# The last batch of each stage written into a tile of the next stage, whose store is waited for one stage later

**Profiler page.** How to read it: one execution, slowest core, us unless ns; L and a number is a source line. 1 busy time by engine, 2 the same in 40 slices (tenths; PEclk the granted TensorE clock), 3 DMA queues, 4 the chain that set the end, 5 groups by cost and what they waited for, 6 DMA issues and landing times. The chain is left out here.

```text
span 4164.3 us, 60620 instructions
## 1 busy us (share of the span) xinstructions
PE 3688.5 (89%) x17520; PEld 2214.7 (53%) x17520; DVE 2371.9 (57%) x6484; ACT 1794.2 (43%) x4090; POOL 1670.5 (40%) x1891
## 2 busy tenths in 40 slices
PE   6999999999869999899899989868999999658995
PEld 3556655565535555555455555534555555345664
DVE  6677777677555564233556633426666666355556
ACT  2445544445435555211455541114555555303444
POOL 2343434333366675001666632321222221265664
PEclk9999999999889999999999999978999999859997
DMA  6555765566211111354011121123222222048994
GB/s 105 71 77 65 96 83 79 68 86 81 50 53 36 40 50 53 137 198 173 26 41 50 38 76 51 61 64 75 62 59 67 62 52 53 24 142 291 311 296 132
DMA packets 224948, 378.27 MB, mean 91 GB/s; under 512 B 39212, under 2 KB 156401, under 8 KB 218321
## 3 DMA queue, kind: packets, MB, share of 16 engines
q1 hardware_dynamic: 208832, 352.04, 36.0%
q0 software_dynamic: 6480, 17.77, 1.1%
q10 hardware_dynamic: 9408, 5.78, 0.5%
HBM read 170.16 MB, written 85.26 MB: 61 GB/s over the span
## 5 line engine op out<-in xcount | busy, mean ns | idle before, releaser
L758 DVE CUSTOM_DVE_ANT_0 a_ps<-a_ps,a_mask 128x128 f32<-128x128 f32 (+3 forms) x1024 | 479.9, 513 | 197.7 <-PE a_ps L513 179.7
L368 POOL TENSOR_SCALAR_AFFINE_SELECT a_probs_c<-a_probs_c 128x256 f32<-128x256 f32 (+1 forms) x384 | 188.1, 506 | 669.8 <-ACT a_probs_c L663 669.1
L2479 ACT ACTIVATE c_probsT<-c_ps 128x512 f32<-128x512 f32 x512 | 298.8, 601 | 332.8 <-PE c_ps L2301 323.7
L2618 DVE TENSOR_REDUCE c_neg_max<-c_ps 128x1 f32<-128x512 f32 x512 | 337.1, 684 | 155.8 <-PE c_ps L2289 154.4
L663 ACT ACTIVATE a_probs_c<-a_ps 128x512 f32<-128x512 f32 x640 | 345.1, 602 | 102.1 <-PE a_ps L531 70.0
L513 PE MATMUL a_ps<-a_packed_qk 65*128 65x128 f32 (+3 forms) x1024 | 339.5, 375 | 46.8 <-DVE a_maxima L758 26.8
L1094 POOL TENSOR_TENSOR w_probs<-w_probs,w_inv 128x1024 f32<-128x1024 f32 x128 | 242.5, 1895 | 334.6 <-DVE w_inv L1457 334.6
L549 PE MATMUL a_ps<-a_probs_c,a_v 128*64 128x512 f32 (+3 forms) x2048 | 320.1, 457 | 1.0 <-POOL a_probs_c L368 0.8
L531 PE MATMUL a_ps<-a_packed_qk 67*128 67x512 f32 (+3 forms) x1024 | 289.1, 345 | 1.9 <-DMA a_packed_qk<-a_max_half 1.8
L1349 ACT ACTIVATE w_probs<-w_ps_s,w_neg_max 128x256 f32<-128x256 f32 x512 | 236.3, 479 | 67.3 <-DVE w_neg_max L1452 66.6
L2289 PE MATMUL c_ps<-c_packed_qk 68*128 68x512 f32 x512 | 254.2, 501 | 11.6 <-DVE c_neg_max L2618 7.2
(11 more groups left out here) (347 smaller groups left out, 8060.8 us busy)
## 6 DMA issues: line engine op xcount, KB each, us to landing
a_packed_qk<-a_halves SPq DMA_DIRECT2D x512, 128.0 KB, 4.5
d_w<-in_L_ffn_second SPq DMA_DIRECT2D x71, 516.0 KB, 5.1
d_w<-in_L_ffn_first SPq DMA_DIRECT2D x71, 512.0 KB
rows_dram<-f_zeros SPq DMA_DIRECT2D x8, 4128.0 KB
c_packed_qk<-c_halves SPq DMA_DIRECT2D x256, 128.0 KB, 2.3
w_v<-w_v_next SPq DMA_DIRECT2D x16, 1024.0 KB, 4.6
d_rows<-rows_dram SPq DMA_DIRECT2D x71, 129.0 KB
y_dram<-w_out SPq DMA_DIRECT2D x16, 512.0 KB, 3.3
```

The lines of the kernel that those rows point to most:

```text
L758: last = nc.vector.tensor_tensor_reduce(tile, tile, mask[:, (NT - 1 - i) * P:], 1.0, -3e38, ALU.add, ALU.max, accum_out=maxima_of[:, hd // ...
L2479: nc.scalar.activation(probsT[:, q % 2, r, :], ps_again[u % 2][:, :], ACT.Exp).then_inc(exp_done.sem, 1)
L2618: nc.vector.tensor_reduce(neg_max[:, g % 2, 0, s % GS:s % GS + 1], bank("s", s)[:, :], AX.X, ALU.max, negate=True).then_inc(max_ready.sem, 1)
```

**Starting point.**

| | before |
|---|---|
| median of 3 runs | 4143.86 us (4141.88 to 4153.07) |
| profiled execution, its own time | 4166.02 us |
| span of its trace | 4164.3 us |
| mean granted TensorE clock | 0.945 |
| PE busy | 3688.5 us (89%) |
| DVE busy | 2371.9 us (57%) |
| ACT busy | 1794.2 us (43%) |
| POOL (GpSimd) busy | 1670.5 us (40%) |
| DMA | 378.27 MB, mean 91 GB/s |

**Reference program.**

```python
def reference(...):
    x = L0_attn_X                                  # (8, 512, 256) fp32
    x = x + _layernorm(_L0_attn_ref(_layernorm(x), ...))
    x = x + _layernorm(_L0_ffn_ref(_layernorm(x), ...))
    x = x + _layernorm(_L1_attn_ref(_layernorm(x), ...))
    x = x + _layernorm(_L1_ffn_ref(_layernorm(x), ...))
    return x

def _L0_ffn_ref(x, ...):                           # twice: window attention, then gated FFN
    for l in range(2):
        x = _layer(x, ...)
    return x

def _layer(x, wqkv, qs, ksc, wo, lg, lb, w1, b1, w2, b2):
    ...
    x = x + o @ wo                                 # end of window_attention
    ...
    x = x + h @ w2 + b2                            # end of gated_ffn
    return x

def _L1_attn_ref(x, ...):
    x = x + _token_diffusion(_layernorm(x, ...), ...) * gamma1
    x = x + _channel_diffusion(_layernorm(x, ...), ...) * gamma2
    return x

def _L1_ffn_ref(x, gate_w, w1, b1, ln1_g, ln1_b, w2, b2, ln_g, ln_b):
    ...
    out = jnp.einsum('ted,te->td', y, combine)     # two of eight experts for each row
    out = _ln(out + xf, ln_g, ln_b)
    return out.reshape(shape)
```

**Modification.** Stages f0, w1, f1, c and d get a tile `handed` (and all but d a semaphore `arrived`), allocated before their predecessor runs. The predecessor computes its last batch into that tile instead of its own output tile. For w0, f0, w1 and f1 the store to HBM starts from that tile and increments the next stage's `arrived`, and the stage ends without waiting for it: the next stage waits for `arrived` later (window attention after its batch 0 on SyncE, FFN before its batch 1 on SyncE, diffusion attention at the start of GpSimd's work and before batch 0 on SyncE). Diffusion attention doesn't store its last batch at all: the mixture uses the tile as its x[7], and loads one batch less. The seam from a to w0 stays as it was. Diffusion attention uses its `handed` tile as `y` afterwards.

```diff
@@ window_attention
+    if layer:
+        handed, arrived = sb("handed", [P, NT, D]), signal("arrived", 16)
+        own.handed, own.arrived = handed, arrived
...
             body(0, (0, 1), True)
+            if layer:
+                sp.wait_ge(arrived.sem, 16)
             with sp.Fori(1, B - 2) as b:
...
             sp.wait_ge(stored.sem, 16 * B)
             following.ahead_sync(sp)
-            store(B)
-            sp.wait_ge(stored.sem, 16 * (B + 1))
+            standing_wait(sp, y_ready.sem, y_ready.at(B, 0), passed.sem)
+            sp.dma_start(out_v[B - 1], following.handed[:, :, :]).then_inc(following.arrived.sem, 16)
...
-                nc.vector.tensor_tensor(out_sb[:, 2 * half:2 * half + 2, :], x_res[:, 2 * half:2 * half + 2, :],
+                out = following.handed if isinstance(after, int) and after == B else out_sb
+                nc.vector.tensor_tensor(out[:, 2 * half:2 * half + 2, :], x_res[:, 2 * half:2 * half + 2, :],
@@ gated_ffn
+    handed, arrived = sb("handed", [P, NT, D]), signal("arrived", 16)
+    own.handed, own.arrived = handed, arrived
...
             def store(b):
                 sp.wait_ge(y_ready.sem, y_ready.at(b, 1))
+                if b == B - 1:
+                    sp.dma_start(out_v[b], following.handed[:, :, :]).then_inc(following.arrived.sem, 16)
+                    return
                 sp.dma_start(out_v[b], out_sb[:, :, :]).then_inc(stored.sem, 16)
                 sp.wait_ge(stored.sem, stored.at(b, 16))
...
             for b in range(B):
+                if b == 1:
+                    sp.wait_ge(arrived.sem, 16)
...
+                out = following.handed if b == B - 1 else out_sb
                 for t in range(NT):
-                    last = nc.gpsimd.tensor_scalar(out_sb[:, t, :], yn[:, t, :], mv_y[:, t, 0:1], rstd_y[:, t:t + 1],
+                    last = nc.gpsimd.tensor_scalar(out[:, t, :], yn[:, t, :], mv_y[:, t, 0:1], rstd_y[:, t:t + 1],
...
-                nc.gpsimd.tensor_tensor(out_sb[:, :, :], out_sb[:, :, :], x_res[:, :, :], ALU.add).then_inc(y_ready.sem, 1)
+                nc.gpsimd.tensor_tensor(out[:, :, :], out[:, :, :], x_res[:, :, :], ALU.add).then_inc(y_ready.sem, 1)
...
-                    nc.vector.tensor_tensor(out_sb[:, :, :], y_res[:, :, :], ps_y[:, :, :], ALU.add).then_inc(y_ready.sem, 1)
+                    out = following.handed if b == B - 1 else out_sb
+                    nc.vector.tensor_tensor(out[:, :, :], y_res[:, :, :], ps_y[:, :, :], ALU.add).then_inc(y_ready.sem, 1)
@@ diffusion_attention
+    handed, arrived = sb("handed", [P, NT, D]), signal("arrived", 16)
+    own.handed, own.arrived = handed, arrived
...
-        h, y = sb("h", [P, NT, D]), sb("y", [P, NT, D])
+        h, y = sb("h", [P, NT, D]), handed
...
             load_next(0, 1)
+            sp.wait_ge(arrived.sem, 16)
             body(0, (0, 1), True)
...
             following.ahead_sync(sp)
-            store(B - 1)
 
         @block.gpsimd
         def _(pool):
+            pool.wait_ge(arrived.sem, 16)
...
-                nc.gpsimd.tensor_tensor(x_res[:, :, :], x_res[:, :, :], y[:, :, :], ALU.add).then_inc(y_ready.sem, 1)
+                out = following.handed if isinstance(b, int) and b == B - 1 else x_res
+                nc.gpsimd.tensor_tensor(out[:, :, :], x_res[:, :, :], y[:, :, :], ALU.add).then_inc(y_ready.sem, 1)
@@ expert_mixture
+    own.handed = sb("handed", [P, NT, D])
...
     def input_stats(dve, b):
-        dve.wait_ge(x_loaded.sem, x_loaded.at(b, 16))
+        if b < B - 1:
+            dve.wait_ge(x_loaded.sem, x_loaded.at(b, 16))
...
-            x.append(sb(f"x{b}", [P, NT, D]))
+            x.append(sb(f"x{b}", [P, NT, D]) if b < B - 1 else own.handed)
...
-            for b in range(1, B):
+            for b in range(1, B - 1):
                 sp.wait_ge(x_loaded.sem, x_loaded.at(b - 1, 16))
                 sp.dma_start(x[b][:, :, :], x_v[b]).then_inc(x_loaded.sem, 16)
```

**Predicted.** At five seams the kernel was taken to be bound by SyncE's wait for the last store's landing, not by engines' busy shares. Waits and one issue sum to 13.4 us: 4143.9 - 13.4, about 4130.5 us, range 4123 to 4139 us.

**Effect.** The edit hardly moved the run time (-0.43%).

| | before | after |
|---|---|---|
| median | 4149.85 us (4141.88 to 4158.11, 20 runs) | 4131.27 us (4120.08 to 4143.02, 20 runs) |
| ratio to before | | 0.9957, 95% interval 0.9950 to 0.9964 |
| profiled execution's span | 4164.3 us | 4132.2 us |
| mean granted TensorE clock | 0.945 | 0.947 |
| POOL busy | 1670.5 us | 1668.0 us |

The change makes the kernel faster: by 18.6 us between the medians, and by 0.43% (0.36% to 0.50%) by the ratio, which is 17.8 us (15 to 21). The two profiles differ by 32 us, more than the medians, so a single pair of them must not be read as the gain.

What follows compares the result with a forecast made beforehand.

Steps and rivals of the forecast that it cites:

- The sum of the waits: At five seams between stages, SyncE's waits for last stores go: 5.1 + 2.6 + 2.5 + 2.8 + 0.4 = 13.4 us.
- The computation stays: At the seams, the computation, the issues of the other four stores and the two barriers were taken to stay.
- The store in flight takes nothing back: At w1's start, a delay of about a microsecond from the store in flight is absorbed by VectorE's 1.66 us ScalarE wait.
- One load less in the mixture: The mixture's load of x[7] goes, but it is behind the first ones and frees no path; counted as nothing.
- The way to a slower kernel: Later stages shift, TensorE's clock stands a tenth lower in three more slices, about 12 us each: about 4167 us; chance 0.06.
- Chances of 0.53 and 0.41: For the whole kernel: 0.53 for faster by over 0.3%, 0.41 for within 0.3%.

**Why the prediction was right, and which term it left out.**

**The main cause.** At five seams between stages all engines stood still until the store of the last batch had landed, because SyncE waited for it ahead of the barrier. The change takes this wait out. The five seams shrink from 21.8 to 8.7 us in the profiles, and the kernel from 4149.85 to 4131.27 us. That the waits are the cause is shown from both sides: with the tiles kept and only the waits put back the kernel took 4151.33 us (ratio to before 1.0008, 0.9994 to 1.0022), the whole gain gone; and with 20 more waited stores at the seams it took 4207.79 us, 57.5 us more, for seams that had grown by 59.2 us.

**The sum of the waits, 13.4 us: right.** It was made of 5.1 us for two window attentions, 2.6 and 2.5 us for the two FFNs, and 2.8 + 0.4 us for the wait and the issue at the end of diffusion attention. The seams lost 2.56, 2.52, 2.54, 2.45 and 3.08 us, 13.2 us in all. A list of a sequencer's waits gives such a sum directly where nothing else runs.

**"The computation stays": the step that missed.** The prediction counted only the pause and took the work around it for unchanged. The kernel gained 18 us (15 to 21), some 5 us more than the sum. Part of it is the shorter pause's effect on TensorE's clock. In the three stages f0, w1 and f1, TensorE's first 8 transposes took 1.88 to 1.94 us in every profile where the waits stood (pauses of 5.1 to 5.5 us and longer): all or nearly all at the lower level, a granted clock of 0.50. With the waits gone (pauses of 2.6 to 3.0 us) they took 1.06 us, that is 2.4 GHz throughout, in four of nine cases, 1.23 to 1.86 us in three and still 1.94 us in two. The first gated product came 0.85 us earlier in f0 and 0.25 to 0.9 us earlier in f1, the first rotation in w1 0.1 to 0.55 us earlier, together about 1.8 us. The length of the pause alone doesn't settle it: after 2.60 us the transposes of f0 took 1.06 us in both profiles of the changed kernel, after 2.68 us, with four of the five seams changed, 1.94 us; at the seam from w1 to f1 the same pause of 2.97 us gave 1.94 us once and 1.06 us twice. The Trainium skill (TensorE: Matmul & The Clock Gate, Part 1: The HAM clock gate) says that an idle TensorE falls to the lower of two clock levels; the granted clock in f0 agrees, 0.50 for the transposes after the longer pause. This gain is a step and no rate: with pauses longer by 12 us the first gated product came about 1 us later in f0 and f1, and no more than that, and the first rotation in w1 not later at all.

**What stays open.** 13.2 + 1.8 = 15.0 us, at the lower edge of the interval of the gain (15 to 21 us). About 3 us are not located in a stage. They go, at least in part, with the granted clock: its mean was 0.9465 in 38 runs of the kernel before and 0.9486 in 26 of the changed one (0.9469 with the waits back), and within either kernel 0.001 of it goes with about 3 us. Roughly half of the 0.002 is the standing time itself, which lay in part at the lower level (11.5 and 14.7 us of it in the two profiles before, 4.1 and 3.5 us in those after); the other half would be worth about 3 us, the 1.8 us at the starts of stages among them; both are estimates from these rows. At an equal mean clock the changed kernel was 10 to 13 us faster, near the sum of the waits. That the shorter pauses raise the clock beyond the starts of stages is not shown. Diffusion attention was 7 to 11.6 us shorter in both profiles of the changed kernel than in both of before, for a seam of 3.1 us, yet it took 848.2 us, nearly the 847.8 us of one changed profile, where the waits were back and the kernel gained nothing; so that difference can't be put down to the change. It goes with the clock granted in that execution: without its seam the stage took 842 to 845 us in the three profiles with a mean of 0.96 there, 846 to 851 us in the four with 0.95, and 852 us in the one with 0.94. It wasn't tried to hold the clock up through the seams.

**The store in flight takes nothing back: right.** The prediction allowed for a delay of about a microsecond at the start of w1 while the last store of f0 was still moving. VectorE used the tables 4.63 us after the stage's start instead of 4.31 us, 0.3 us later (4.46 to 4.92 us over three profiles with the store in flight, 4.07 to 4.32 us over three without), and its first rotation was not later at all but earlier (6.84 us against 7.39 us). Of the new waits only GpSimd's in diffusion attention shows in the trace, 1.4 us into the stage, ahead of two small copies.

**One load less in the mixture, counted as nothing: right.** The mixture took 508.8 us with seven loads in the second profile of the kernel before, 506.9 us with seven and four more stores at each seam, and 509.1 us with seven and only the other four seams changed; with six it took 507.4, 509.2, 509.7 and 509.9 us. The 519.1 us of the first profile stand alone among eight.

**The way to a slower kernel**, a lower granted clock over three slices of the page because all later work shifts, didn't come: the mean granted clock was 0.945 before and 0.947 after in the first profiles, and 0.9465 and 0.9486 over the runs. The prediction read the slices of the page as moving between 8 and 9 tenths; three of the forty stand at 7, 5 and 7.

**The predicted time**, 4130.5 us against a measured 4131.27 us, is closer than the reasoning deserves, and that is luck: the sum was taken off the median of three runs, 4143.86 us, which lay 6 us under the median of twenty, 4149.85 us. The gain that was forecast, 13.4 us or 0.32%, was some 5 us too small. Chances of 0.53 and 0.41 were given for sides of a bound at 0.3% that the forecast gain barely passed; the measured ratio of 0.9957 lies clearly beyond it.

**What to carry to other kernels.**

Where stages are divided by a barrier, look in the waits of the issuing sequencer for the landing of the last store: nothing hides it, and it can be added up from the list of waits (13.4 us forecast, 13.2 us measured). Let the last result lie in a buffer that outlives the stage, and wait for its store where the next stage has work; the Trainium skill (DMA: Bandwidth & Descriptors, Rules for kernel authors) has this as issuing early and waiting late, and here it was worth 2.5 us a seam, or 3.1 us where the store could be left out. When the gain is a few tenths of a per cent, profile the old kernel twice before a difference between two profiles is explained: one stage of unchanged code differed by 10 us here.

**What the runs showed of the hardware.**

- After a TensorE pause of 5.1 to 5.5 us at a seam the first 8 transposes took 1.88 to 1.94 us in all twelve cases, all or nearly all of it at a granted clock of 0.50; after one of 2.6 to 3.0 us they took 1.06 us in four of nine cases and 1.94 us in two, with pauses of equal length (2.97 us) on both sides. A pause 12 us longer cost f0 and f1 only about 1 us more.
- Executions of the same code differ in their mean granted clock (0.944 to 0.950 over 38 runs of the kernel before), and their times go with it, about 3 us for each 0.001.
- A 512 KB store from SBUF to HBM that nothing disturbed took 0.4 us to issue and 2.5 to 2.6 us more until its semaphore showed, in 20 repeated stores as in the single ones.
- With a 512 KB store still in flight, the loads of w1 delivered their tables 4.5 to 4.9 us after its start, without it 4.1 to 4.3 us.
- VectorE can pause in the middle of a row of small operations, 1.92, 1.76 and 2.29 us in one execution and not in the second profile of the same code, with a releaser in the trace that can't be right.
